# Gates of two mixtures of experts spread by DMA from one SBUF row, and relu and gate in one VectorE operation

## The chip, the cores and the metric

The kernel runs on one core of a Trainium2 chip. The metric is the device time of one execution in microseconds (us), from the start of the program to its end, as the median of several runs. The program is launched once and computes the whole tower, weights loaded from HBM included.

## What is computed

The reference is a language-model tower of four layers on 32 sequences of 128 tokens, 64 features wide. Each layer adds an attention-like part and a mixture of experts to the residual. The parts that matter here are the mixtures of the first and third layer:

```
def L0_ffn(x):                                  # first mixture: 16 experts, hidden 128, top 2
    v, i = top_k(x @ gate_w + gate_b, 2);  w = softmax(v)
    h = relu(x @ w1[e] + b1[e]);  o = h @ w2[e] + b2[e]         # for every expert e
    return layernorm(x + sum_k w[k] * o[i[k]]) * gamma + beta

def L2_ffn(x):                                  # third mixture: 8 experts, hidden 64, top 2
    p = softmax(x @ router_w.T);  rw, re = top_k(p, 2);  rw = rw / rw.sum()
    return x + sum_e combine[:, e] * (gelu(x @ w1[e] + b1[e]) @ w2[e] + b2[e])
```

The second mixture takes one of 32 experts, and the fourth a binary-gated product of signs. All is in float32. The kernel computes every expert for every token and multiplies by the gate, which is zero for those not chosen.

## The kernel before

The 32 sequences are cut into four units (u = 0 to 3) of eight sequences. A unit has two lanes of four tiles; a lane's 64 features lie on one half of the 128 partitions, and its 4 x 128 = 512 tokens along the free dimension (W = 512). Every unit has a PSUM tensor of its own with two banks, b0 and b1, and SBUF tensors h, xn, xT, fm, fm2, v, xs, big_a, hid, gs, g3.

Each engine runs the four units' programs interleaved. A program is a Python generator that yields before each step, and `in_order` takes the next step of the stream that the string `TURNS[engine]` names: s for setup, t for the later part of setup, 0 to 3 for the units. So the order on each engine is written out by hand, and an instruction that waits on a semaphore holds all behind it on that engine. SP has no such string: it issues the loads, then the four stores of `out` (L388).

**Gating** (`top2`, VectorE): 20 steps from the logits to the two weights on the chosen experts, then four more (L1229 to L1232) that split the float32 gates into three bf16 parts, which lie side by side in g3. TensorE turns them (L756), ScalarE copies the turned gates out of PSUM, once in bf16 into gTb (L566) and once in float32 into fm2 (L568); the latter is the moving operand of the bias matmul (L804 for the first mixture, L927 for the third), which starts the sum in b1. After it, row D * l + e of fm2 holds the gates of lane l and expert e (plus their parts in further rows).

**A mixture's item** is one expert (or, in the third mixture, one pair of experts with 64 hidden features each) of one lane. The first mixture has 32 items a unit, the third 8. Each goes through these steps:

- TensorE `up`: two matmuls into b0, with the high and low parts of the weights (L728, L729)
- ScalarE `hidden`: relu or gelu with bias from b0 into hid (L584)
- TensorE `replicate`: one bf16 matmul of a 0/1 selection with gTb into b0 (L767), which sums the three parts and puts this expert's gate on all 128 partitions (half of them for each of the two experts in the third mixture)
- VectorE `gated`: hid = b0 * hid (L1239)
- TensorE `down`, once both lanes of an expert are done: two matmuls into b1 (L735)

b0 serves both up and replicate, so the next item's `up` waits for `gated` of the one before (hid_gated). hid has two slots per lane (RING = 2).

Of the kernel before, what the change touches and what calls it, by code (L numbers as in the profile page):

```python
# [4 lines left out]
P = 128  # L5
D = 64
LANES = 2
# [6 lines left out]
RING = 2  # L14

# [12 lines left out]
SPLIT = 3  # L28
# [15 lines left out]
TURNS = {  # L44
    "POOL": (
        "sttttttttttttttttttttttttttttt01230102312300000111011222231332303230000100002111131122221132233323233300"
        "0000111112221232333233"
    ),
    "ACT": (
        "sssttt01020013112302233001001100102010220203011023310310103102210332102301201320130213021302130213021302"  # L50
        "13021302130213021302130213021302130213021301213201231020132013201231230232310023132102331201300210230011"
        "03020230303021031122131111012331202102213201213023232003323313232201133132321200301120303200312200301112"
        "03310110012232121233013210032123112030020323002030223010030110300033101010120101010221013101012023312012"
        "10130230123012312013023023123120131230231203201031231023021302103123120320120310213210230231031201231203"
        "20310312012312032031031201231203203103120120321323132121321323132121321323132121321321332232323322323232"
        "333333"
    ),
    "PE": (
        "stt00101023121302300012101100300000020022200000100011301031330010110101001021101220132001023310213012201"
        "23001230112013302130202130213102133021302021302131021330213020213021310213302130202130213102133021302021"  # L60
        "30213102133021302021302131021330213020213021310213302130202130213102130321323121121312332212311210321021"
        "03202131321321322102312332322323233232230230203313212130133333030102300202001201000130233300101310211012"
        "21111112312103230220213221231232213320132033330332321321212333332202010110030300300000202200000101031103"
        "31111101012110210212120123112321231203120322232033123022001300200130023323021003003001003233023000023003"
        "00101002000031002103110011003110011003101100110021131100210011011200112001122300122312210011322011300211"
        "33001223300112233001122330112230011233001223300223311223311223001123301122331002233112200332200311200331"
        "10223311002213300221133002231100233110223311220013322001122003321100322110332211002213300223311200331122"
        "03011220331122003312200331210033112203011220331122003312200331210033112203011220331122003312200331210033"
        "11220311220332211332213321133221132211332211332213321133221132211332211332213321133221132211332213322133"
        "23322322332233223323322322332233233233333333333"  # L70
    ),
    "DVE": (
        "stssstttttttttttttttttttttttttttttttt0100110123022132330023000110011100120000000000000012300000100000123"
        "11110111212101211101211113022132201231212103212220322222103322133033232323123230232312033333333133303321"
        "02301201320130123012301230123012301230123012301230123012301230123012301230123000120310020013201023102000"
        "13020012300001211310203102131102130012300000001212232113212032212111211131331232133133223213222020101102"
        "11332012333123312030230333022300322202020220302330111331333313000300000111001011212210211002100000001000"
        "00303223202312213212021200002331313121303013033312321210121310121210121211312013131203111221313021231210"
        "32121322022232222122230300310333232103232323200132303013300033303302130332330100201032111021301230112131"
        "11230112122321213022112312221303323212312103322333233012333231332023231330321032132013201320123012301230"  # L80
        "1230123012312312321323233"
# [23 lines left out]
CB = columns([("w2_0", E0 * D), ("b2_0", P), ("rank0", E0), ("rank1", E1), ("rank2", E2), ("b1_0", E0),  # L105
# [18 lines left out]
CBIN = columns([("sel0", LANES * E0), ("sel1", LANES * E1), ("sel2", LANES * E2), ("sum3", LANES * P),  # L124
                ("spots3", LANES * D), ("own3", E3)])
CSEL = columns([("sel0", LANES * E0), ("sel1", LANES * MT * P), ("sel2", LANES * MT * P), ("sum3", LANES * P),
# [3 lines left out]
def tower(nc, ids, emb_w, logs, wa, wb, wc, wd, wup, wrow, binary, ballots, out):  # L130
# [6 lines left out]
    with ExitStack() as ctx:  # L137
# [36 lines left out]
        def chosen(name, l, m):  # L174
            c = CSEL[name][0]
            if name == "sel0":
                return kbin[:, c + E0 * l + m:c + E0 * l + m + 1].broadcast_to([P, P])
            c += (CSEL[name][1] - c) // LANES * l + P * m
            return kbin[:, c:c + P]
# [28 lines left out]
        neg_half = sb("neg_half", [P, SEQS])  # L208

# [16 lines left out]
        def view(ap, a, n, **sizes):  # L226
# [20 lines left out]
        gh = [xT[u][:, SEQS * E1:SEQS * E1 + SEQS * E0 // 2].bitcast(BF16).rearrange("p (j e) -> p j e", e=E0)  # L247
              for u in units]
# [11 lines left out]
        ph = big_a[2][:, :, :].rearrange("p a (b s) -> p (a b) s", s=P)  # L260

        def cc(name, rows=P):
# [27 lines left out]
        c_ready = sem("c_ready")  # L290

# [25 lines left out]
        stored = signal("stored")  # L317

# [11 lines left out]
        (AC_R0, AC_V0, AC_EXPG0, AC_G0B, AC_G0, AC_F0, AC_Q1, AC_EXP1, AC_W1, AC_G1, AC_F1, AC_Q2, AC_K2, AC_Z2,  # L330
         AC_EXPG2, AC_G2B, AC_G2, AC_F2, AC_X3, AC_F3) = range(1, 21)
# [6 lines left out]
        R_M0, R_M2 = 1, 1 + LANES * E0  # L338
        DN_M0, DN_M1, DN_M2 = 1, 1 + E0, 1 + E0 + MT

        TOP2_STEPS, TOP1_STEPS, SPLIT_STEPS = 20, 7, 4
        PEAK2 = 14
        GATING_AT = {G_M0: 0, G_M1: TOP2_STEPS + SPLIT_STEPS, G_M2: TOP2_STEPS + SPLIT_STEPS + TOP1_STEPS}
        GATING_END = {G_M0: TOP2_STEPS + SPLIT_STEPS, G_M1: TOP2_STEPS + SPLIT_STEPS + TOP1_STEPS,
                      G_M2: 2 * (TOP2_STEPS + SPLIT_STEPS) + TOP1_STEPS}

        def norm_at(ln, part):
            return NORM_N * ln + part

# [24 lines left out]
        with nc.Block() as block:  # L374
            @block.sync
            def _(sp):
                sp.dma_start(ids_sb[:, :], ids).then_inc(ids_in, 16)
                sp.dma_start(ka[:, :], wa).then_inc(a_in, 16)
                for i in range(2):
                    cut = slice(HALF_RAW * i, HALF_RAW * (i + 1))  # L380
                    for part in (slice(0, D), slice(D, P)):
                        sp.dma_start(up_raw[i][part, :], wup[:, cut]).then_inc(up_in, 16)
                sp.dma_start(kb[:, :], wb).then_inc(b_in, 16)
                sp.dma_start(bin_raw, binary).then_inc(bin_in, 16)
                sp.dma_start(w3_raw, ballots).then_inc(w3_in, 16)
                for u in units:
                    sp.wait_ge(h_new[u], H_OUT)
                    sp.dma_start(out[u].rearrange("j p d -> p j d"), h[u][:, :, :]).then_inc(stored[u], 16)  # L388
                for u in units:
                    sp.wait_ge(stored[u], 16)  # L390

            @block.gpsimd
            def _(pool):
# [32 lines left out]
                def program(u):  # L426
# [5 lines left out]
                    def shift(base, free, beta):  # L432
                        yield
                        pool.wait_ge(h_new[u], base)
                        pool.wait_ge(pe_step[u], free)
                        if u == 0:
                            pool.wait_ge(rows_in, 16)
                        G.tensor_tensor(shifted[u], h[u][:, :, :], crow(beta), ALU.add).then_inc(pool_step[u], 1)
# [58 lines left out]
            def _(act):  # L497
# [18 lines left out]
                def later():  # L516
# [6 lines left out]
                    for name, each in (("sel0", 1), ("sel1", F1), ("sel2", F2), ("sum3", 1)):  # L523
# [15 lines left out]
                def program(u):  # L539
# [23 lines left out]
                    def turned_gates(step):  # L563
                        yield
                        act.wait_ge(pe_step[u], step)
                        act.activation(gTb[u], b1, ACT.Copy).then_inc(act_step[u], 1)  # L566
                        yield
                        act.activation(fm2[u][:, :], b1, ACT.Copy).then_inc(act_step[u], 1)  # L568

                    def hidden(i, m, first, down, bias, func):  # L570
                        yield
                        if first + i == Z_M0:
                            if u == 0:
                                act.wait_ge(b_in, 16)
                                act.wait_ge(b_ready, 2)
                            if u == 1:
                                act.wait_ge(bin_ready, 1)
                                act.wait_ge(w3_ready, 1)
                            if u >= 2:
                                act.wait_ge(up_ready, 2)  # L580
# [17 lines left out]
                    def gates0():  # L598
                        yield from exp_of_difference(G_M0)
                        yield from turned_gates(PE_G0)  # L600

                    gates = gates0()
                    for i in range(LANES * E0):
                        e = i // LANES
                        yield from hidden(i, e, Z_M0, DN_M0, cb("b1_0")[:, e:e + 1], ACT.Relu)
                        if i == 0:
                            yield from gates
# [947 lines left out]
```

## Time and profile before

| | |
|---|---|
| median of 3 runs | 737.31 us (733.14 to 738.37) |
| profiled execution | 734.02 us |
| its span, first to last instruction | 732.2 us |
| mean granted TensorE clock | 0.930 of full speed |
| moved by DMA | 7.46 MB |

The span is what the profile's rows divide. The 1.8 us between it and the execution's own time lie around the first and last instruction.

### The profile page before, as it was taken

What the parts mean: (1) busy time and instruction counts of PE and PEld (TensorE: products, weight loads), DVE (VectorE), ACT (ScalarE), POOL (GpSimd) and SP (SyncE); (2) the same over time, 40 slices, a digit from 0 to 9 for tenths busy, and PEclk for the clock granted to TensorE, in tenths of its full rate; (3) what the DMA queues carried; (4) which work ended last, traced back from release to release, by engine and by line L of the source; (5) the groups of instructions that cost most, each with busy time, mean ns of one, the idle gap of its engine ahead of it and who ended that gap; (6) DMA issues with size and microseconds to landing.
All of it is one profiled execution on the core that took longest, in us unless ns stands there. A gap on an engine that the chain in (4) does not pass through costs nothing.

```text
span 732.2 us, 8720 instructions
## 1 busy us (share of the span) xinstructions
PE 605.3 (83%) x3130; PEld 321.9 (44%) x3130; DVE 484.2 (66%) x947; ACT 389.5 (53%) x667; POOL 180.7 (25%) x146
## 2 busy tenths in 40 slices
PE   0009788999999998898999758678988899999995
PEld 0007643443444353456745444235444554444542
DVE  0796877655454769876686998779789953333321
ACT  0234424544455545442466535454454469999984
POOL 6763011100000304341043347323224420000000
PEclk9999668999999999997899987778999989999998
DMA  9300000000000000000000000000000000000001
GB/s 211 98 13 1 1 1 0 1 0 1 1 0 1 0 2 1 2 1 2 1 0 1 1 0 0 1 0 1 0 1 1 1 0 1 1 0 1 16 14 29
DMA packets 6842, 7.46 MB, mean 10 GB/s; under 512 B 5136, under 2 KB 5392, under 8 KB 6800
## 3 DMA queue, kind: packets, MB, share of 16 engines
q1 hardware_dynamic: 5200, 4.42, 2.3%
q10 hardware_dynamic: 576, 1.45, 0.9%
q0 software_dynamic: 1024, 1.05, 0.7%
q8 instruction: 24, 0.39, 0.2%
q14 instruction: 18, 0.15, 0.1%
HBM read 5.87 MB, written 1.05 MB: 9 GB/s over the span
## 4 chain that ended last, share of the span: by engine, by line
PE 61%; DVE 23%; ACT 8%; issue 5%; DMA 2%; POOL 1%; SPq 0%; DVEq 0%; ACTq 0%
PE ps L735 11%; PE ps L1006 9%; PE ps L984 7%; PE ps L728 6%; PE ps L729 4%; PE ps L767 4%; ACT hid L584 3%; PE ps L858 3%; DVE hid L1239 3%; DMA hid<-wup 2%; PE ps L723 2%; DVE total L1139 2%; DVE xn L1142 2%; PE ps L995 2%; DVE xs L1176 2%
## 5 line engine op out<-in xcount | busy, mean ns | idle before, releaser
L1239 DVE TENSOR_TENSOR hid<-ps,hid 128x512 f32<-128x512 f32 x160 | 105.2, 686 | 73.4 <-PE ps L767 72.9
L683 ACT ACTIVATE hid<-ps 128x512 bf16<-128x512 f32 x256 | 134.4, 618 | 30.4 <-PE ps L1006 28.2
L584 ACT ACTIVATE hid<-ps,kb 128x512 f32<-128x512 f32 x128 | 82.4, 685 | 95.5 <-PE ps L729 95.4
L1006 PE MATMUL ps<-xs,w3z 128*128 128x512 f32 x256 | 118.9, 536 | 5.5 <-ACT hid L683 3.7
L430 POOL TENSOR_TENSOR inv_std<-var,neg_half 128x8 f32<-128x8 f32 x44 | 75.6, 1720 | 174.5 <-DVE var L1148 174.2
L728 PE MATMUL ps<-xs,up_hi 128*128 128x512 f32 x192 | 98.5, 513 | 14.3 <-DVE hid L1239 12.2
L984 PE MATMUL ps<-hid,kbin 128*128 128x512 bf16 x256 | 100.2, 394 | 0.2 <-ACT hid L683 0.2
L1430 DVE TENSOR_TENSOR xs<-ps,big_a 128x512 fp32r<-128x512 f32 x64 | 43.8, 689 | 70.3 <-PE ps L995 70.2
L729 PE MATMUL ps<-xs,up_lo 128*128 128x512 f32 x192 | 79.3, 413 | 0.0
L584 ACT ACTIVATE hid<-ps,kd 128x512 f32<-128x512 f32 x64 | 43.6, 686 | 58.1 <-PE ps L729 30.9
L767 PE MATMUL ps<-xT,kbin 128*128 128x512 bf16 x160 | 58.9, 401 | 15.5 <-ACT hid L584 15.4
L728 PEld LDWEIGHTS ps<-xs,up_hi 128*128 128x128 f32 x192 | 37.7, 197 | 72.5 <-issue 34.2
L735 PE MATMUL ps<-hid,kb 128*64 128x512 f32 x256 | 69.3, 635 | 0.0
L1006 PEld LDWEIGHTS ps<-xs,w3z 128*128 128x128 f32 x256 | 49.9, 196 | 31.4 <-ACT hid L683 17.1
L723 PE MATMUL ps<-ka,xn 128*128 128x128 f32 x144 | 26.7, 318 | 33.9 <-DVE xn L1154 33.8
L984 PEld LDWEIGHTS ps<-hid,kbin 128*128 128x128 bf16 x256 | 24.8, 97 | 47.9 <-issue 39.9
L545 ACT ACTIVATE sq<-xn 128x512 f32<-128x512 f32 x44 | 27.6, 628 | 33.2 <-DVE xn L1142 33.1
L443 POOL TENSOR_TENSOR v<-xn,krow 128x512 f32<-128x512 f32 x8 | 11.3, 1414 | 133.2 <-DVE xn L1142 133.2
L767 PEld LDWEIGHTS ps<-xT,kbin 128*128 128x128 bf16 x160 | 14.1, 99 | 66.8 <-ACT hid L584 47.0
L729 PEld LDWEIGHTS ps<-xs,up_lo 128*128 128x128 f32 x192 | 38.3, 199 | 4.2 <-issue 1.4
L723 PEld LDWEIGHTS ps<-ka,xn 128*128 128x128 f32 x144 | 20.3, 164 | 42.9 <-issue 31.2
L735 PE MATMUL ps<-hid,kd 128*64 128x512 f32 x128 | 37.8, 677 | 1.0 <-ACT hid L584 0.8
(249 smaller groups left out, 984.8 us busy)
## 6 DMA issues: line engine op xcount, KB each, us to landing
hid<-wup SPq DMA_DIRECT2D x4, 391.0 KB, 13.3
out<-h SPq DMA_DIRECT2D x4, 256.0 KB, 2.3
kd<-wd ACTq DMA_DIRECT2D x1, 911.0 KB, 12.9
kb<-wb SPq DMA_DIRECT2D x1, 885.0 KB, 16.8
sq<-emb_w,ids_sb POOLq DMA_INDIRECT x32, 3.0
ka<-wa SPq DMA_DIRECT2D x1, 320.0 KB, 3.5
krow<-wrow ACTq DMA_DIRECT2D x1, 312.0 KB, 5.6
hid<-ballots SPq DMA_DIRECT2D x1, 256.0 KB, 17.1
```

What stands on the lines that cost most here:

```text
L430: G.tensor_tensor(inv_std[u][:, :], var[u][:, :], neg_half[:, :], ALU.pow).then_inc(norm_rstd[u], 1)
L584: act.activation(hid[u][:, i % LANES, m % RING, :], b0, func, bias=bias).then_inc(hid_made[u], 1)
L683: act.activation(sg[u][:, n % SUMS, :], b0, ACT.Sign).then_inc(s_made[u], 1)
L723: last = pe.transpose(b0[:, tile(t)], pair(xn[u], t), ident)
L728: pe.matmul(b0, up_hi[:, a:a + P], xs[u][:, l, :], start=True, stop=False)
L729: return pe.matmul(b0, up_lo[:, a:a + P], xs[u][:, l, :], start=False, stop=(name != "w1_1"))
L735: last = pe.matmul(ps[u][half(l), 1, :], weights, hid[u][:, l, m % RING, :], start=False, stop=stop)
L767: pe.matmul(b0, chosen(name, l, m), gTb[u], start=True, stop=True).then_inc(rep_made[u], 1)
L984: pe.matmul(b1, chosen("sum3", n // BLOCKS % LANES, 0), sg[u][:, n % SUMS, :], start=(n == 0), stop=(n == LANES * GROUPS * BLOCKS - 1)).th ...
L1006: pe.matmul(b0, w3z[:, j, 2 * b:2 * (b + 1), :].rearrange("p i o -> p (i o)"), xs[u][:, l, :], start=True, stop=True).then_inc(w_made[u], 1)
L1239: V.tensor_tensor(to, b0, to, ALU.mult).then_inc(hid_gated[u], 1)
L1430: V.tensor_tensor(xs[u][:, l, :], b0, big_a[u][:, l, :], ALU.mult).then_inc(u_made[u], 1)
```

## The change

Five edits go together:

- SP gets a program for each unit and an order of its own in TURNS. For every item of the first mixture it issues one DMA that reads one row of fm2 (512 floats in one partition) and writes it to all 128 partitions of a slot; in the third mixture two DMAs, each to 64 partitions. A unit has four slots (SLOTS = 4): the two lanes of big_a, fm and xT, each with a semaphore of its own. The DMA waits until the item four earlier has been gated.
- `replicate` goes, and with it sel0 and sel2 in the constants, the bf16 copy gTb of these two mixtures, and the four splitting steps.
- In the first mixture ScalarE's relu goes: VectorE computes max(b0, -b1) * gate from PSUM and the slot into hid (`gated0`). Since relu(z + b) = max(z, -b) + b, the missing b1 * gate, carried through w2, is added to the bias b2 once in the setup (two float32 matmuls into ps[2], three VectorE operations and two small additions; b2_ready). In the third mixture (`gated2`) gelu stays on ScalarE, and VectorE multiplies hid by the slot in SBUF, so the next `up` waits for ScalarE alone.
- GpSimd's `shift` after the first mixture also waits for the last four gates.
- All orders in TURNS are written anew. Steps of the units now stand between the steps of the setup.

The diff, cut:

```
+SLOTS = 4
-SPLIT = 3
...
+        slots = [[big_a[u][:, 0, :], big_a[u][:, 1, :], fm[u][:, :], xT[u][:, :]] for u in units]
...
+                    def spread_gates(first, i, step, source, per):
+                        yield
+                        if i == 0:
+                            sp.wait_ge(act_step[u], step)
+                        if i >= SLOTS:
+                            sp.wait_ge(hid_gated[u], first + i - SLOTS)
+                        n = P // per
+                        for k in range(per):
+                            sp.dma_start(slots[u][i % SLOTS][n * k:n * (k + 1), :],
+                                         fm2[u][source + k:source + k + 1, None, :].broadcast_to([1, n, W])
+                                         ).then_inc(gate_in[u][i % SLOTS], 16)
+
+                    for i in range(LANES * E0):
+                        yield from spread_gates(HG_M0, i, AC_G0, D * (i % LANES) + i // LANES, 1)
+                    for i in range(LANES * MT):
+                        yield from spread_gates(HG_M2, i, AC_G2, D * (i % LANES) + 2 * (i // LANES), 2)
...
-                        act.activation(gTb[u], b1, ACT.Copy).then_inc(act_step[u], 1)
-                        yield
                         act.activation(fm2[u][:, :], b1, ACT.Copy).then_inc(act_step[u], 1)
...
+                    pe.wait_ge(b_in, 16)
+                    for i in range(2):
+                        last = pe.matmul(ps[2][:, i, :], cb("b1_0t"), kb[:, a + W * i:a + W * (i + 1)], start=True, stop=True)
+                    last.then_inc(fold_made, 1)
...
-                    def replicate(name, l, m):
-                        pe.matmul(b0, chosen(name, l, m), gTb[u],
-                                  start=True, stop=True).then_inc(rep_made[u], 1)
...
                         if i:
-                            pe.wait_ge(hid_gated[u], R_M0 + i - 1)
+                            pe.wait_ge(hid_gated[u], HG_M0 + i - 1)
                         up("w1_0", e, l).then_inc(z_made[u], 1)
                         if i == 0:
                             yield from gates
-                        yield
-                        pe.wait_ge(hid_made[u], Z_M0 + i)
-                        replicate("sel0", l, e)
...
-                            pe.wait_ge(hid_gated[u], R_M2 + i - 1)
+                            pe.wait_ge(hid_made[u], HM_M2 + i - 1)
...
-                    def gated(i, m, made, first):
-                        yield
-                        dve.wait_ge(hid_made[u], made + i)
-                        dve.wait_ge(rep_made[u], first + i)
-                        to = hid[u][:, i % LANES, m % RING, :]
-                        V.tensor_tensor(to, b0, to, ALU.mult).then_inc(hid_gated[u], 1)
+                    def gated0(i):
...
+                        dve.wait_ge(z_made[u], Z_M0 + i)
+                        dve.wait_ge(gate_in[u][i % SLOTS], gate_landed(HG_M0, i))
+                        if e >= RING:
+                            dve.wait_ge(down_done[u], DN_M0 + e - RING)
+                        V.scalar_tensor_tensor(hid[u][:, l, e % RING, :], b0, floor0[:, e:e + 1], slots[u][i % SLOTS],
+                                               ALU.max, ALU.mult).then_inc(hid_gated[u], 1)
+
+                    def gated2(i):
+                        m, l = divmod(i, LANES)
+                        yield
+                        dve.wait_ge(hid_made[u], HM_M2 + i)
+                        dve.wait_ge(gate_in[u][i % SLOTS], gate_landed(HG_M2, i))
+                        to = hid[u][:, l, m % RING, :]
+                        V.tensor_tensor(to, slots[u][i % SLOTS], to, ALU.mult).then_inc(hid_gated[u], 1)
```

## Rows read from the trace of the kernel before

**Rows 1.** The page: busy time of each engine, and the chain by engine.

```profile
PE 605.3 (83%) x3130; PEld 321.9 (44%) x3130; DVE 484.2 (66%) x947; ACT 389.5 (53%) x667; POOL 180.7 (25%) x146
...
PE 61%; DVE 23%; ACT 8%; issue 5%; DMA 2%; POOL 1%; SPq 0%; DVEq 0%; ACTq 0%
```

**Rows 2.** Stretches: from:to, length, busy by engine, then clock, DMA share, GB/s.

```profile
core 0: us, PE busy (x) PEld busy (x) DVE busy (x) ACT busy (x) POOL busy (x), PEclk, DMA share, GB/s
...
90.00:140.00 50.00, 43.24 (x154) 20.12 (x153) 36.63 (x102) 20.97 (x36) 7.10 (x5) 0.83 0.00 1
140.00:240.00 100.00, 98.49 (x390) 41.55 (x390) 49.90 (x79) 48.65 (x77) 1.28 (x1) 1.00 0.00 1
...
450.00:560.00 110.00, 89.04 (x361) 45.00 (x361) 92.04 (x185) 52.76 (x82) 37.02 (x26) 0.88 0.00 1
```

**Rows 3.** Chain that ended last, 197.7 to 208.2 us: start, length, what.

```profile
197.82 1.87 PE ps L735 x8
...
202.29 0.39 PE ps L767
202.68 0.23 PE ps L728
...
205.76 0.23 PE ps L767
...
207.00 0.76 PE ps L767 x3
...
208.22 1.87 PE ps L735 x8
```

**Rows 4.** Costliest groups of the page, and spread and place of some.

```profile
L1239 DVE TENSOR_TENSOR hid<-ps,hid 128x512 f32<-128x512 f32 x160 | 105.2, 686 | 73.4 <-PE ps L767 72.9
...
L584 ACT ACTIVATE hid<-ps,kb 128x512 f32<-128x512 f32 x128 | 82.4, 685 | 95.5 <-PE ps L729 95.4
...
L767 PE MATMUL ps<-xT,kbin 128*128 128x512 bf16 x160 | 58.9, 401 | 15.5 <-ACT hid L584 15.4
...
L767 PE MATMUL ps<-xT,kbin x160: 378/390/650, 91.5 to 556.3; 128*128 128x512 bf16 x160
...
L735 PE MATMUL ps<-hid,kb x256: 592/592/1117, 99.8 to 306.4; 128*64 128x512 f32 x128
...
L804 PE MATMUL ps<-fm,kb x8: 590/592/1061, 89.8 to 141.0; 128*128 128x512 f32 x8
...
L927 PE MATMUL ps<-fm,kd x8: 592/592/937, 444.7 to 516.7; 128*128 128x512 f32 x8
```

**Rows 5.** VectorE groups by shape, a splitting step, ScalarE's two copies.

```profile
L1142 DVE SCALAR_TENSOR_TENSOR xn<-total,h 128x512 f32<-128x512 f32 x32 | 23.3, 728 | 0.7
...
L1232 DVE TENSOR_TENSOR g<-g,xT x8: 216/254/316, 86.4 to 512.6; 128x128 f32<-128x128 f32 x4, 128x64 f32<-128x64 f32 x4
...
88.37 0.60 ACT L566 ACTIVATE xT<-ps 128x512 bf16<-128x512 f32 x1 [3.83 <-PE ps L756]
```

**Rows 6.** DMA that stores out, on SP: issue in ns, time to landing.

```profile
L388 SPq DMA_DIRECT2D out<-h x4: 372/381/403, 684.8 to 729.4; - x4
...
out<-h SPq DMA_DIRECT2D x4, 256.0 KB, 2.3
```

**Rows 7.** Stretches of the loading phase; the last three columns: clock, DMA share, GB/s.

```profile
4.00:6.00 2.00, 0.80 (x2) 0.50 (x2) 0.09 (x1) 0.28 (x1) 1.39 (x3) 1.00 0.89 169
...
14.00:18.00 4.00, 0.00 (x0) 0.00 (x0) 0.00 (x0) 0.00 (x0) 2.87 (x4) 1.00 1.06 215
21.00:22.00 1.00, 0.00 (x0) 0.00 (x0) 1.00 (x4) 1.00 (x1) 0.69 (x2) 1.00 1.08 383
...
hid<-wup SPq DMA_DIRECT2D x4, 391.0 KB, 13.3
...
krow<-wrow ACTq DMA_DIRECT2D x1, 312.0 KB, 5.6
hid<-ballots SPq DMA_DIRECT2D x1, 256.0 KB, 17.1
```

More of the change, by code:

```diff
@@ L290, in tower @@
         c_ready = sem("c_ready")
+        fold_made = sem("fold_made")
+        fold_step = sem("fold_step")
+        b2_ready = sem("b2_ready")
         gathered = signal("gathered")
@@ L317, in tower @@
         stored = signal("stored")
+        gate_in = [[sem(f"gate_in_{u}_{s}") for s in range(SLOTS)] for u in units]
         (LN_A0, LN_M0, LN_IN0, LN_A1, LN_M1, LN_A2, LN_IN2, LN_OUT2, LN_M2, LN_A3, LN_M3) = range(11)
@@ L337, in tower, with gate_landed @@
         Z_M0, Z_M1, Z_M2 = 1, 1 + LANES * E0, 1 + LANES * (E0 + MT)
-        R_M0, R_M2 = 1, 1 + LANES * E0
+        HM_M1, HM_M2 = 1, 1 + LANES * MT
+        HG_M0, HG_M2 = 1, 1 + LANES * E0
         DN_M0, DN_M1, DN_M2 = 1, 1 + E0, 1 + E0 + MT
-        TOP2_STEPS, TOP1_STEPS, SPLIT_STEPS = 20, 7, 4
+        TOP2_STEPS, TOP1_STEPS = 20, 7
         PEAK2 = 14
-        GATING_AT = {G_M0: 0, G_M1: TOP2_STEPS + SPLIT_STEPS, G_M2: TOP2_STEPS + SPLIT_STEPS + TOP1_STEPS}
-        GATING_END = {G_M0: TOP2_STEPS + SPLIT_STEPS, G_M1: TOP2_STEPS + SPLIT_STEPS + TOP1_STEPS,
-                      G_M2: 2 * (TOP2_STEPS + SPLIT_STEPS) + TOP1_STEPS}
+        GATING_AT = {G_M0: 0, G_M1: TOP2_STEPS, G_M2: TOP2_STEPS + TOP1_STEPS}
+        GATING_END = {G_M0: TOP2_STEPS, G_M1: TOP2_STEPS + TOP1_STEPS, G_M2: 2 * TOP2_STEPS + TOP1_STEPS}
         def norm_at(ln, part):
             return NORM_N * ln + part
+        GATE_DMAS = {HG_M0: 1, HG_M2: 2}
+        def gate_landed(first, i):
+            earlier = 16 * LANES * E0 // SLOTS if first == HG_M2 else 0
+            return earlier + 16 * GATE_DMAS[first] * (i // SLOTS + 1)
         def half(l):
@@ L376, in _ @@
             def _(sp):
[L377 to L384, printed above, removed]
@@ L385, in _, with setup @@
-                sp.dma_start(w3_raw, ballots).then_inc(w3_in, 16)
-                for u in units:
+                def setup():
+                    yield
+                    sp.dma_start(ids_sb[:, :], ids).then_inc(ids_in, 16)
+                    sp.dma_start(ka[:, :], wa).then_inc(a_in, 16)
+                    for i in range(2):
+                        cut = slice(HALF_RAW * i, HALF_RAW * (i + 1))
+                        for part in (slice(0, D), slice(D, P)):
+                            sp.dma_start(up_raw[i][part, :], wup[:, cut]).then_inc(up_in, 16)
+                    sp.dma_start(kb[:, :], wb).then_inc(b_in, 16)
+                    sp.dma_start(bin_raw, binary).then_inc(bin_in, 16)
+                    sp.dma_start(w3_raw, ballots).then_inc(w3_in, 16)
@@ new lines, in later, with program @@
+                def later():
+                    yield
+                def program(u):
+                    def spread_gates(first, i, step, source, per):
+                        yield
+                        if i == 0:
[11 more added lines that the diff above has]
+                        yield from spread_gates(HG_M2, i, AC_G2, D * (i % LANES) + 2 * (i // LANES), 2)
+                    yield
@@ L387, in _ @@
                     sp.wait_ge(h_new[u], H_OUT)
                     sp.dma_start(out[u].rearrange("j p d -> p j d"), h[u][:, :, :]).then_inc(stored[u], 16)
+                in_order("SP", setup(), later(), [program(u) for u in units])
                 for u in units:
@@ L435, in shift @@
                         pool.wait_ge(pe_step[u], free)
+                        if beta == "be0":
+                            for slot in range(SLOTS):
+                                pool.wait_ge(gate_in[u][slot], gate_landed(HG_M0, LANES * E0 - SLOTS + slot))
                         if u == 0:
@@ L522, in later @@
                     act.wait_ge(bin_in, 16)
-                    for name, each in (("sel0", 1), ("sel1", F1), ("sel2", F2), ("sum3", 1)):
+                    for name, each in (("sel1", F1), ("sum3", 1)):
                         (a, b), (s, e) = CSEL[name], CBIN[name]
@@ L596, in program @@
                     yield from turned_parts(X_M0)
[L598 to L607, printed above, removed]
+                    yield from exp_of_difference(G_M0)
+                    yield from turned_gates(PE_G0)
                     yield
@@ L698, in later @@
                     yield
+                    pe.wait_ge(b_in, 16)
+                    a = CB["w2_0"][0]
+                    for i in range(2):
+                        last = pe.matmul(ps[2][:, i, :], cb("b1_0t"), kb[:, a + W * i:a + W * (i + 1)], start=True, stop=True)
+                    last.then_inc(fold_made, 1)
+                    yield
                     pe.wait_ge(a_in, 16)
@@ L717, in turn_norm @@
                             pe.wait_ge(a_in, 16)
+                        if u == 2 and ln == LN_A0:
+                            pe.wait_ge(fold_step, 2)
                         if u == 3 and ln == LN_A0:
@@ L821, in program @@
                     yield
-                    pe.wait_ge(hid_gated[u], R_M0 + LANES * E0 - 1)
+                    pe.wait_ge(hid_gated[u], HG_M0 + LANES * E0 - 1)
                     down("w2_0", E0 - 1, True)
@@ L1063, in exponential @@
                         then(V.tensor_tensor(dst, p, ex_i[:, 0:n].bitcast(F32), ALU.mult))
+                    yield
+                    dve.wait_ge(b_in, 16)
+                    V.tensor_scalar(floor0[:, :], cb("b1_0"), -1.0, None, ALU.mult)
+                    dve.wait_ge(fold_made, 1)
+                    own = cb("own0")
+                    for i in range(2):
+                        V.tensor_tensor(fold[:, i, :, :], ps[2][:, i, :].rearrange("p (e d) -> p e d", d=D),
+                                        own[:, 8 * i:8 * (i + 1)][:, :, None].broadcast_to([P, 8, D]),
+                                        ALU.mult).then_inc(fold_step, 1)
+                    dve.wait_ge(fold_step, 2)
+                    V.tensor_reduce(fold_sum[:, :], fold.rearrange("p i e d -> p d (i e)"), X, ALU.add).then_inc(fold_step, 1)
+                    dve.wait_ge(fold_step, 3)
+                    a = CB["b2_0"][0]
+                    for l in lanes:
+                        bias = kb[half(l), a + D * l:a + D * (l + 1)]
+                        V.tensor_tensor(bias, bias, fold_sum[half(l), :], ALU.add).then_inc(b2_ready, 1)
                     yield
@@ L1213, in top2 @@
                         l1, l2, diff, e, den, p1, p2 = (gs[u][:, i, :] for i in (0, 1, 3, 4, 5, 6, 7))
-                        parts = [g3[u][:, :, E * i:E * (i + 1)] for i in range(SPLIT)]
-                        short = gh[u][:, :, 0:E]
                         yield from copy_logits(use, E)
@@ L1234, in gated @@
[L1234 to L1239 removed]
+                        yield from gating_step(lambda: V.tensor_tensor(g3[u][:, :, 0:E], w1, w2, ALU.add), *zeroed)
+                    def gated0(i):
+                        e, l = divmod(i, LANES)
+                        yield
+                        if i == 0:
+                            dve.wait_ge(b2_ready, 2)
+                            if u == 0:
+                                dve.wait_ge(b_ready, 2)
+                            if u == 1:
+                                dve.wait_ge(bin_ready, 1)
+                                dve.wait_ge(w3_ready, 1)
+                            if u >= 2:
+                                dve.wait_ge(up_ready, 2)
+                        dve.wait_ge(z_made[u], Z_M0 + i)
[4 more added lines that the diff above has]
+                                               ALU.max, ALU.mult).then_inc(hid_gated[u], 1)
@@ L1260, in program @@
                             dve.wait_ge(waves, 1)
+                        if u == 3 and l == 0:
+                            dve.wait_ge(b2_ready, 2)
                         dve.wait_ge(pe_step[u], PE_S0)
@@ L1269, in program @@
                     for i in range(LANES * E0):
-                        yield from gated(i, i // LANES, Z_M0, R_M0)
+                        yield from gated0(i)
                     yield
@@ L1383, in program @@
                     for i in range(LANES * MT):
-                        yield from gated(i, i // LANES, Z_M2, R_M2)
+                        yield from gated2(i)
                     yield
```

108 lines of the change are left out of this document (45 added, 63 removed).

## The prediction, written before the change was run

> **What bounds the kernel now.** First I read the page's shares of busy time: TensorE 605.3 of 732.2 us, VectorE 484.2, ScalarE 389.5, and in the chain that ended last TensorE has 61% [rows 1]. Then the stretches, because a mean hides stages: from 140 to 240 us, the middle of the first mixture, TensorE is busy 98.49 of 100 us, while between 450 and 560 us (third mixture with the last layer's start) it is at 89 of 110, and the DMA engines stand at 0.00 in all of them [rows 2]. Last the chain itself in one period of the steady part: the same four down matmuls (x8 in the records) return at 197.82 and 208.22 us, so 10.4 us for 8 items (an item is one expert of one lane of one unit; four units, two lanes), 1.30 us each. Inside it each replicate matmul (L767) takes 0.23 us of the chain where it runs behind another (0.76 for three) and 0.39 where it stood waiting for ScalarE's relu [rows 3]. So the first mixture is TensorE's, and VectorE (8 x 0.686 = 5.5 us of 10.4) and ScalarE (8 x 0.685) have room [rows 3, 4].
>
> **What is taken away.** 128 replicate matmuls of the first mixture and 32 of the third: 160 records, 58.9 us of overlapping busy time, 160 x 0.23 = 37 us of TensorE's chain [rows 3, 4]. With them go 128 relu copies on ScalarE (82.4 us busy, hidden today) [rows 4], and four VectorE steps and one ScalarE copy in each of eight gatings (0.25 us for a step, 2.3 us per gating with the copy of about 0.6, partly hidden) [rows 5]. The VectorE operation that takes relu and gate together is not in the trace; nearest are the same engine's tensor_tensor on one PSUM and one SBUF operand, 0.686 us, and a scalar_tensor_tensor of 128x512, 0.728 us [rows 4, 5]. I take 0.70; even 0.73 x 8 = 5.8 us fits in the period.
>
> **What is added.** One gate is one row of 512 floats, written to 128 partitions: 128 x 2 KB = 262,144 bytes per item, 128 items in the first mixture and 32 in the third, 42 MB where the whole kernel now moves 7.5. All of them go through SP's queue in a written-out order, each waiting until VectorE has used the slot four items earlier. SP's own time is no bound: its out DMA takes 0.38 us to issue [rows 6], 192 x 0.38 = 73 us over hundreds. A gate's latency of 2 to 3 us (2.3 us for the 256 KB of out [rows 6]) would be hidden too, since four slots a unit and four units keep up to 16 gates ahead.
>
> Throughput is the question, and it decides this prediction. To stay behind TensorE, whose item would shrink to 1.30 - 0.23 = 1.06 us, the gates need 262,144 / 1.06 = 247 GB/s. Three stretches of the loading phase show what the 16 engines deliver [rows 7]. From 21 to 22 us, rows into all 128 partitions (binary and ballots, 2 KB a row like ours): 383 GB/s at a DMA share of 1.08, 24 GB/s an engine. From 14 to 18 us almost only wup is under way, into 64 partitions at a time, with rows of 6 KB: 215 GB/s at a share of 1.06. The engines are as busy, longer rows should go no slower, and yet each moves about half. So what limits there is the way into the memory: 64 partitions offer half of what 128 do, and two engines queue for one way. With 16 ways for 128 partitions and 8 for 64, a way carries 215 / 8 = 27 GB/s; by the whole-width load it is at least 383 / 16 = 24. The source of every gate is one partition: all 128 rows of a gate are read from it, through one way. I find nothing in the trace that reads SBUF so, and nothing that would widen that way.
>
> The price of one gate is then 262,144 / 27,000 = 9.7 us, or 10.9 at 24 GB/s, against 1.06 us of TensorE. Lane 0 reads partition e and lane 1 partition 64 + e, and SP's order mostly alternates them; if two neighbours in the queue overlapped fully, two ways would work at once and a gate would cost 4.9 us. Each engine takes its 8 rows of a gate and then 8 of the next, and its rows barely overlap (shares of 1.06 and 1.08 [rows 7]), so all 16 are mostly at the same gate; some reading ahead across the border there must be. I take 7.5 us, between the ends and nearer to one way than to two (35 GB/s).
>
> The Trainium skill states this as a rule (SBUF — State Buffer, Door 1: The DMA port swizzle): partitions share 16 ports of about 27 GB/s, partitions 0..63 reach only 8 of them, and a load into partitions 0..3 was measured at 27.6 GB/s. The trace agrees on the half: 215 GB/s [rows 7]; that a read of one partition is held the same way no run here shows. By 27.6 for every gate it would be 9.5 us a gate and about 1,920 us in all.
>
> **The sum**, against the profiled execution, 734.0 us (span 732.2 and 1.8 around it; the median of the runs shown is 737.3). Unit 0's first gates are ready at 89.8 [rows 4]; two gating steps' worth of work less and units 0 and 1 started before the constants are done could bring this forward, the folding of the bias (two fp32 matmuls, three VectorE operations of about 0.7 us) could push it back some 3 us: I take 85, with 65 to 93 as ends. First mixture: 128 x 7.5 = 960 us in place of 89.8 to 306.4. What follows its last down matmul stays, 732.2 - 306.4 = 426 us, because the orders are written out and no engine may pass its wait. The third mixture's 32 gates, 240 us, take the place of the 112 us from its first bias matmul at 444.7 to its last replicate at 556.7 [rows 4]: +128. Sum 85 + 960 + 426 + 128 + 2 = 1,601. VectorE waits for the landed gate; behind that wait stand all of VectorE's later steps for the other units, TensorE's next up matmul of the unit (it waits for hid_gated), SP's next gate, and GpSimd's shift, so nothing fills the time. Nothing of the 37 us taken from TensorE is seen any more; its clock, which already falls to a mean of 0.83 in a stretch with gaps (90 to 140 us [rows 2]), will fall to the lower level during the waits, and even matmuls at 1.2 GHz (1.12 us for a down matmul where it takes 0.59 [rows 4]) fit into 7.5 us an item.
>
> The ends: two ways at once, 85 + 624 + 426 + (156 - 112) + 2 = 1,181; one way at 24 GB/s, 85 + 1,402 + 426 + (351 - 112) + 2 = 2,154. One way at 27 gives 1,961. Work of the early units that slides under the waits, and an earlier start, can take another 100 off the low end.
>
> **Rivals.** *The engines read a single row as fast as they write a tile* (the other side). Then 383 GB/s [rows 7] makes 0.68 us a gate, under the 1.06 us of TensorE, and it decides as soon as the single row is read at over 247 GB/s. TensorE's period is 10.4 - 1.9 = 8.5 us, 16 periods save 30 us, the third mixture's 32 x 0.23 another 7, and the earlier start and shorter gating about 12: 734 - 49 = 685 us, between 660 and 715. The Trainium skill speaks for it in one place (DMA: Bandwidth & Descriptors, Where 436 GB/s comes from): for SBUF to SBUF the fabric's 435 GB/s binds; no run here shows such a copy. Against it: the halved rate of the 64-partition loads.
>
> *A shared source costs only a factor of two.* Between 4 and 6 us mostly krow is loaded, one row of HBM spread over 128 partitions: 169 GB/s at a share of 0.89 [rows 7]. At that rate a gate takes 1.55 us, the first mixture 198 us against 217 now, its end moves from 306 to 283, which would be 711 us; with something lost in the ramp I put 715 (700 to 735). For it: it is the only spread row in the trace. Against it: HBM has many ways to the same bytes, a partition has not.
>
> *The DMA doesn't spread.* If the leading one of the source pattern kept the copy on one engine, that engine's 24 GB/s [rows 7] would give 10.9 us a gate, the forecast's upper end; I count it there.
>
> **How the numbers follow.** Forecast 0.84 (1,600 us; its range, from the ends above, 1,080 to 2,160); rows read at full rate 0.10 (685); factor of two 0.05 (715); something else near today's time 0.01. The range given is the forecast's own, which leaves out the 0.15 of the fast cases. A difference under 1% can't be told from none here. Faster by over 1%: 0.14, within 1%: 0.02, slower: 0.84.
>
> **What would show it.** Right: in the first mixture DMA share near 1 at only 27 to 54 GB/s, VectorE's idle time before the new operation ended by the gate's DMA, a landing time per gate of tens of us (several queue), TensorE idle for most of it at the lower clock, and 42 MB more in the queue of SP. Wrong: a DMA rate over 200 GB/s there and TensorE's period at about 8.5 us (the first rival), or 160 to 170 GB/s with a period near 12 us for 8 items (the second). The sum is off in size if the rate is not 35 GB/s; each gate's price then shows as the mixture's length over 128.

## The result and the profile after

The changed kernel takes 1,323.01 us (median of 4 runs, 1,319.26 to 1,324.92) against 736.64 us before (4 runs, 733.14 to 738.37): 1.797 times as long, 95% interval 1.789 to 1.804. The profiled execution took 1,324.92 us, its span is 1,323.1. Executions of one program can differ by a per cent or two: of the whole-tile kernel below, the one whose trace is shown was such a slow one (714.59 us) and is left out of its ratio.

The page of the changed kernel, its busy times, 40 slices of 33 us and chain, answers to [rows 1]:

```profile
PE 716.9 (54%) x2951; PEld 370.2 (28%) x2974; DVE 490.5 (37%) x921; ACT 302.8 (23%) x529; POOL 178.5 (13%) x146
...
PE   1652654233444334453324489886345523789998
...
PEclk9656666556655666555655685897655666599999
DMA  6068888888888888888888800005848888300001
GB/s 167 13 33 55 56 56 56 56 56 56 53 50 56 38 49 48 55 39 42 46 41 38 40 2 1 0 1 23 40 21 40 40 40 32 20 1 1 1 2 31
...
DMA 35%; SPq 28%; PE 21%; DVE 7%; issue 5%; POOL 2%; ACT 1%; another core or an unknown queue 0%; DVEq 0%; ACTq 0%
```

Where TensorE had 61% of the chain, the gate DMAs and the queue that issues them have 63%. The slices say how: the DMA engines are busy at 8 tenths through nearly all of the first mixture and most of the third, and they move 56 GB/s, later about 40. The same 8 tenths go with both rates, so the busy share doesn't give the rate here.

Stretches of the changed kernel (columns as in [rows 2]; the last three are clock, DMA share, GB/s), which answer to [rows 2] and [rows 7]:

```profile
72.00:300.00 228.00, 104.40 (x303) 47.17 (x302) 71.94 (x177) 16.19 (x29) 3.27 (x2) 0.61 0.85 54
630.00:760.00 130.00, 49.31 (x116) 19.44 (x116) 27.98 (x44) 4.92 (x8) 7.55 (x5) 0.58 0.84 41
905.00:1142.00 237.00, 106.88 (x322) 59.45 (x324) 94.07 (x187) 52.47 (x79) 44.05 (x29) 0.61 0.78 36
1142.00:1323.00 181.00, 167.40 (x706) 86.64 (x718) 85.18 (x122) 139.32 (x271) 19.74 (x13) 0.95 0.03 7
```

The first and last of the instructions that mark the stages (answers for one line or tile; ns min/median/max, then first and last start), beside [rows 4] and [rows 6]:

```profile
L825 PE MATMUL ps<-fm,kb x8: 1055/1061/1220, 73.6 to 231.9; 128*128 128x512 f32 x8
...
L761 PE MATMUL ps<-hid,kb x256: 592/1061/1117, 97.9 to 766.5; 128*64 128x512 f32 x128
...
L945 PE MATMUL ps<-fm,kd x8: 590/826/1220, 903.7 to 1035.4; 128*128 128x512 f32 x8
...
L1285 DVE TENSOR_TENSOR hid<-xT,hid x8: 683/692/693, 935.0 to 1142.2; 128x512 f32<-128x512 f32 x8
...
L410 SPq DMA_DIRECT2D big_a<-fm x96: 463/4591/7559, 72.7 to 1107.4; - x96
...
DMA to landing us min/median/max: 6.9/15.5/26.0
```

| stage | before | after | difference |
|---|---|---|---|
| start to the first bias matmul (L804; L825) | 89.8 | 73.6 | -16.2 |
| to the last down matmul of the first mixture | 216.6 | 692.9 | +476.3 |
| to the third mixture's first bias matmul | 138.3 | 137.2 | -1.1 |
| to its last gate (+0.4 or +0.7 for its length) | 112.0 | 239.2 | +127.2 |
| to the end of the span | 175.5 | 180.2 | +4.7 |
| span | 732.2 | 1,323.1 | +590.9 |

So 604 us come from the two stages in which gates are spread, and no other stage changed by more than 16.2. A gate of the first mixture costs 692.9 / 128 = 5.4 us, one of the third 239.2 / 32 = 7.5.

A stretch of the timeline of the changed kernel, in the first mixture (start, length, engine, line; in brackets idle time and what ended it):

```profile
298.28 5.31 SPq L410 DMA_DIRECT2D big_a<-fm  x1
303.64 9.06 SPq L410 DMA_DIRECT2D fm<-fm  x2
308.94 0.75 DVE L1276 SCALAR_TENSOR_TENSOR hid<-ps,floor,big_a 128x512 f32<-128x512 f32 x1 [13.42 <-DMA big_a<-fm]
309.74 0.29 PEld L754 LDWEIGHTS ps<-xs,up_hi 128*128 128x128 f32 x1 [11.51 <-DVE hid L1276]
```

VectorE waits 13.42 us for a gate, TensorE's next up matmul waits for VectorE. An issue on SP lasts 4.6 us in the median where it took 0.38 before [rows 6]. One gate per 5.4 us that lands 15.5 us after its issue began means about three under way at a time, the one that SP is still issuing among them, not the 16 that the slots would allow.

### The profile page after: what moved, and what is told of

Its sections match the earlier page's. It is cut to its first block, busy times and chain, and to the rows that moved or that the text cites. A ratio compares the mean times of both kernels' runs of the same rounds, so it can differ in the third digit from the quotient of the medians.

```text
span 1323.1 us, 8323 instructions
## 1 busy us (share of the span) xinstructions
PE 716.9 (54%) x2951; PEld 370.2 (28%) x2974; DVE 490.5 (37%) x921; ACT 302.8 (23%) x529; POOL 178.5 (13%) x146
## 4 chain that ended last, share of the span: by engine, by line
DMA 35%; SPq 28%; PE 21%; DVE 7%; issue 5%; POOL 2%; ACT 1%; another core or an unknown queue 0%; DVEq 0%; ACTq 0%
SPq L410 28%; DMA big_a<-fm 17%; DMA fm<-fm 12%; DMA xT<-fm 6%; PE ps L1022 5%; PE ps L1000 4%; PE ps L761 2%; PE ps L876 1%; PE ps L1011 1%; POOL sq L431 1%; PE ps L754 1%; DVE hid L1276 1%; DMA sq<-emb_w,ids_sb 1%; PE ps L749 1%; PE ps L755 1%
## 5 line engine op out<-in xcount | busy, mean ns | idle before, releaser
L754 PE MATMUL ps<-xs,up_hi 128*128 128x512 f32 x192 | 131.3, 684 | 391.1 <-DVE hid L1276 387.0
L754 PEld LDWEIGHTS ps<-xs,up_hi 128*128 128x128 f32 x192 | 49.7, 259 | 514.1 <-DVE hid L1276 472.0
L1276 DVE SCALAR_TENSOR_TENSOR hid<-ps,floor,big_a 128x512 f32<-128x512 f32 x64 | 47.8, 750 | 299.1 <-DMA big_a<-fm 186.9
L761 PE MATMUL ps<-hid,kb 128*64 128x512 f32 x256 | 105.8, 937 | 6.2 <-DVE hid L1276 6.1
L755 PE MATMUL ps<-xs,up_lo 128*128 128x512 f32 x192 | 104.4, 544 | 0.0
L1276 DVE SCALAR_TENSOR_TENSOR hid<-ps,floor,xT 128x512 f32<-128x512 f32 x32 | 24.0, 749 | 118.0 <-DMA xT<-fm 70.8
L475 POOL TENSOR_TENSOR fm<-h,krow 128x512 f32<-128x512 f32 x8 | 10.3, 1292 | 422.6 <-DMA xT<-fm 422.6
L1276 DVE SCALAR_TENSOR_TENSOR hid<-ps,floor,fm 128x512 f32<-128x512 f32 x32 | 23.9, 750 | 102.8 <-DMA fm<-fm 62.7
L755 PEld LDWEIGHTS ps<-xs,up_lo 128*128 128x128 f32 x192 | 54.1, 282 | 3.9 <-issue 1.8
L1285 DVE TENSOR_TENSOR hid<-big_a,hid 128x512 f32<-128x512 f32 x16 | 11.5, 721 | 93.4 <-DMA big_a<-fm 93.4
```

What stands on the lines that cost most here:

```text
L754: pe.matmul(b0, up_hi[:, a:a + P], xs[u][:, l, :], start=True, stop=False)
L755: return pe.matmul(b0, up_lo[:, a:a + P], xs[u][:, l, :], start=False, stop=(name != "w1_1"))
L761: last = pe.matmul(ps[u][half(l), 1, :], weights, hid[u][:, l, m % RING, :], start=False, stop=stop)
L1276: V.scalar_tensor_tensor(hid[u][:, l, e % RING, :], b0, floor0[:, e:e + 1], slots[u][i % SLOTS], ALU.max, ALU.mult).then_inc(hid_gated[u], 1)
```

## The experiments

Three theories stood at the start. Theory 1 is the prediction's: all bytes of a gate are read from one partition, which can be read through one way of 27 to 28 GB/s, shared with its neighbours. Theory 2: SP's queue or the DMAs' issue is the limit, wherever the bytes come from. Theory 3: a source row that is repeated is slow by itself.

**Read the whole tile in place of one row.**

```
-  fm2[u][source + k:source + k + 1, None, :].broadcast_to([1, n, W])
+  fm2[u][n * k:n * (k + 1), :]
```

> Every gate DMA moves the same bytes to the same slots at the same places in SP's order, but reads its own partition's row in each partition (the whole tile) and not one row: the gates are no longer those of the expert, all else is computed as before. Theory 1 (a partition is read through one way of about 28 GB/s, and the gates of the two lanes share two): nothing is left of the wait, a gate costs 262,144 bytes / 383 GB/s = 0.7 us, and the kernel comes out below the one before: 737 less 37 us of replicate matmuls and up to 25 us of earlier start and shorter gating, 675 to 705 us. Theory 2 (SP's queue or the DMA's issue is the limit: L410 takes 4.6 us in the median to issue and stands with 28% in the chain): 160 gates in 192 DMAs stay as slow, about 1,320 us.

Measured: 702.0 us (median of 4, 698.73 to 714.59; 698.9 for the three that the ratio counts); before 736.0; ratio 0.949 (0.942 to 0.957), which is 37 us. The same 160 gates in the same 192 DMAs, and the loss is gone. One stretch of this run in its first mixture, and SP's issue line:

```profile
140.00:240.00 100.00, 97.72 (x512) 46.94 (x510) 72.83 (x118) 7.08 (x12) 9.42 (x7) 0.97 0.57 216
...
L410 SPq DMA_DIRECT2D big_a<-fm x96: 461/465/1322, 75.2 to 509.3; - x96
...
DMA to landing us min/median/max: 2.2/2.3/4.3
```

TensorE is busy 97.72 of 100 us again while 216 GB/s go by at a DMA share of 0.57; the issue takes 0.465 us and a gate lands in 2.3. Theory 2 is out: the same DMAs in the same queue issue ten times as fast when the source is a whole tile, so the long issue follows from slow gates ahead of it. VectorE's new operation takes 0.74 to 0.75 us, where 0.70 was taken.

**Read a row of one group of four partitions.**

```
-  spread_gates(HG_M0, i, AC_G0, D * (i % LANES) + i // LANES, 1)
+  spread_gates(HG_M0, i, AC_G0, i // LANES % 4, 1)              # third: 2 * (i // LANES) % 4
```

> The row that each gate DMA reads is moved to partitions 0 to 3 for both lanes and all experts: wrong gates, same bytes, same number of DMAs, one way into the memory. Theory 1: all gates at 28 to 31 GB/s, 8.5 to 9.4 us each. The first mixture's 691 us become 1,090 to 1,200, the third's 237 become 270 to 300: 1,323 + 400 to 510 + 35 to 65, so 1,760 to 1,900 us. Theory 2 (queue or issue), and theory 3 (a repeated source row is slow by itself, wherever it lies): no change, 1,323 us.

Measured: 1,965.5 us (one run). From 200 to 1,000 us:

```profile
200.00:1000.00 800.00, 191.52 (x518) 71.00 (x518) 81.70 (x143) 7.22 (x12) 8.10 (x6) 0.53 0.89 27
...
L410 SPq DMA_DIRECT2D big_a<-fm x96: 463/9695/9739, 75.6 to 1736.3; - x96
```

27 GB/s, 9.7 us a gate: one way, as 215 / 8 had it in the prediction. The time is 65 us above the upper end of what was expected because I had put 28 to 31 GB/s. The same repeated rows, only at other partitions, cost 640 us more: theory 3 is out. Units stand at different experts here: counted in SP's order, 93 of the 127 pairs of neighbours in the first mixture read different rows of the four. That this helps nothing shows that the four share a way.

**Read every gate from another group of four.**

```
+  source = 4 * (issued[0] // 2 % 8) + D * (issued[0] % 2) - k      # k is added again below
+  issued[0] += 1
```

> The row read is taken from another group of four partitions with every DMA, 16 groups in turn (wrong gates, same bytes and DMAs). A gate lands 16 us after issue at one gate per 5.4 us, so three gates are under way at once. Theory 1 with gates overlapping as far as their ways differ: three ways, 84 GB/s, 3.1 us a gate; the first mixture 400 us in place of 691, the third no longer bound (112 in place of 237): about 910 us, 850 to 1,000. Theory 1 with only two neighbours overlapping: 56 GB/s everywhere, 4.7 us, first mixture 600, third 150: about 1,145. Theories 2 and 3: 1,323 us.

Measured: 1,144.9 us (one run), the second of the two answers that theory 1 allowed. From 100 to 600 us:

```profile
100.00:600.00 500.00, 243.37 (x711) 98.73 (x709) 119.12 (x203) 16.38 (x27) 15.55 (x11) 0.59 0.89 58
```

58 GB/s with 16 different groups in turn, 2.1 times the 27 of one way: about two neighbours in the queue overlap, and no more at this size of DMA.

**The same with right results: rows of the experts four partitions apart.**

```
-  V.tensor_tensor(g3[u][:, :, 0:E], w1, w2, ALU.add)
+  V.tensor_tensor(apart(u, E), own_way(w1), own_way(w2), ALU.add)   # expert e in column 4 * (e % 8) + e // 8
-  spread_gates(HG_M0, i, AC_G0, D * (i % LANES) + i // LANES, 1)
+  spread_gates(HG_M0, i, AC_G0, D * (i % LANES) + 4 * (i // LANES % 8) + i // LANES // 8, 1)
...
-  spread_gates(HG_M2, i, AC_G2, D * (i % LANES) + 2 * (i // LANES), 2)
+  spread_gates(HG_M2, i, AC_G2, D * (i % LANES) + 8 * (i // LANES), 2)         # and its second DMA reads row + 4 * k
```

> The same idea with the right results: the gates of the 16 experts are written four columns apart in g3 (expert e to column 4 * (e % 8) + e // 8), so that their rows in fm2 lie in different groups of four partitions, and the bias rows are laid out to match. Units at different experts now mostly read different ways, units at experts that are equal mod 8 still collide. Theory 1: a little above the run with 16 groups in turn, 900 to 1,100 us. Theories 2 and 3: 1,323 us. One VectorE operation per gating writes with a stride, under 0.1 us each.

Measured: 1,157.1 us (1,151.19 to 1,164.16), ratio to before 1.569 (1.556 to 1.582). It ran at 57 GB/s from 100 to 600 us, and it is within 12 us of the run with 16 groups in turn. It lies above the 900 to 1,100 that I wrote for it, since that was counted from the three-way branch. Its stages:

```profile
L761 PE MATMUL ps<-hid,kb x256: 592/1061/1117, 100.3 to 675.8; 128*64 128x512 f32 x128
...
L945 PE MATMUL ps<-fm,kd x8: 592/666/1221, 813.8 to 910.7; 128*128 128x512 f32 x8
...
L1291 DVE TENSOR_TENSOR hid<-xT,hid x8: 683/692/1755, 837.3 to 969.9; 128x512 f32<-128x512 f32 x8
```

The 166 us below the changed kernel are what collisions cost there, and about half lies in each mixture. The first mixture, from its first bias matmul at 75.9 us, takes 600 us in place of 693: counted in the changed kernel's SP order, 16 of 127 pairs of neighbours read one group of four, most of them late (54 GB/s at first, 41 at the end), and here none. The third takes 157 us in place of 239: there the two DMAs of one gate always read neighbouring rows of one group, so 34 of 63 pairs collide (36 GB/s), and here none.

**Smaller DMAs.**

```
+  source = 4 * (issued[0] // 2 % 8) + D * (issued[0] % 2) - k
+  issued[0] += 1
...
-  spread_gates(HG_M0, i, AC_G0, D * (i % LANES) + i // LANES, 1)
+  spread_gates(HG_M0, i, AC_G0, D * (i % LANES) + i // LANES, 4)    # four DMAs of 32 partitions, each from another group
```

> Timing only, wrong gates: as the run with 16 groups in turn (1,145 us, 58 GB/s), but every gate of the first mixture in four DMAs of 32 partitions each, each from another group of partitions. It asks how the engines overlap two ways. If it is by bytes read ahead (about one gate, 16 KB an engine), four small DMAs of 4 KB an engine fit where one stood, four to five ways work at once, 112 GB/s or more, 2.3 us a gate, 128 gates 300 us: about 840 us. If only two DMAs overlap, whatever their size, it stays at 58 GB/s and 1,145 us. SP's issue, 0.46 us each, allows 1.85 us a gate.

Measured: 995.6 us (one run). Its first mixture from 100 to 500 us:

```profile
100.00:500.00 400.00, 239.80 (x784) 99.39 (x782) 135.85 (x228) 18.32 (x30) 20.60 (x14) 0.69 0.90 79
```

79 GB/s, 3.3 us a gate: between the two answers. That is the rate of about three ways (2.9 times 27), so the overlap is neither a fixed two DMAs nor simply the bytes of one gate. What sets it stays open; no run here looks inside the engines.

**The third mixture alone freed.**

```
+  (fm2[u][n * k:n * (k + 1), :] if per == 2 else
+   fm2[u][source + k:source + k + 1, None, :].broadcast_to([1, n, W]))
```

> Only the third mixture's gate DMAs read the whole tile (its gates wrong), the first mixture's read one row as in the changed kernel. This divides the loss. If each mixture loses what its gates' length says, the third's 237 us (905 to 1,142) become about the 100 us of the run in which all gates read the whole tile (429 to 528): 1,323 less 125 to 140, 1,185 to 1,200 us, and the first mixture keeps 480 us of loss. Against it: if the two losses are not additive (work that slid under the first one's waits comes back), over 1,250.

Measured: 1,186.4 us (one run), 137 us less than the changed kernel. In its trace the third mixture takes 110 us (892.5 to 1,002.0), as before, 130 less than in the changed kernel, and the first mixture, which the edit leaves alone, still takes 682 us of 693. Nothing of the third's gain is lost elsewhere, so the losses add.

**Only the replicate matmuls removed, from the kernel before.**

```
-  replicate("sel0", l, e)          # and sel2; gates left out
-  dve.wait_ge(rep_made[u], first + i)
```

> The kernel before with its own orders and its relu on ScalarE, without the 160 replicate matmuls: VectorE multiplies hid by the up matmul's result that still lies in b0 (gates left out of the first and third mixture). It gives the price of these matmuls by themselves. By the prediction's sum 160 x 0.23 = 37 us: about 700 us. If the earlier start and the shorter gating gave the larger part of what the run with whole-tile gates gained (736 to 702), it stays above 715.

Measured: 705.9 us (699.89 to 709.11), ratio 0.958 (0.949 to 0.967). The chain of this run shows the steady period (start, length, what):

```profile
190.64 1.87 PE ps L735 x8
...
197.63 1.01 PE ps L735 x4
...
199.31 1.87 PE ps L735 x8
```

8.67 us for 8 items where it was 10.4 [rows 3]; the prediction had 8.5. The removal alone is worth 28 us by the medians and 31 by the ratio, of the 37 that the run with whole-tile gates gained by its ratio. The earlier start, the shorter gating and the joined relu bring at most a few us on top; the two intervals overlap, so it isn't shown that they bring any. The first bias matmul starts at 76.0 us in the whole-tile run and at 90.7 here, the last down matmul of the first mixture at 278.0 and 284.3: more than half of the earlier start is gone by then.

**Spread from HBM.** The one spread row of the trace before came from HBM at 169 GB/s [rows 7], the price of the prediction's second rival. So ScalarE's queue stores the turned gates there, and SP reads the rows from there:

```
+  spread_from = nc.dram_tensor("gates_out", [UNITS, 2, P, W], F32, kind="Internal").ap()
...
+  act.dma_start(spread_from[u, use], fm2[u][:, :]).then_inc(gates_out[u], 16)      # after turned_gates
...
-  sp.wait_ge(act_step[u], step)
+  sp.wait_ge(gates_out[u], 16 if per == 1 else 32)
-  fm2[u][source + k:source + k + 1, None, :].broadcast_to([1, n, W])
+  spread_from[u, per - 1, source + k:source + k + 1, :].broadcast_to([n, W])
```

> Right results, all orders as in the changed kernel. ScalarE's queue stores the turned gates (256 KB per unit and mixture) in HBM, and SP's gate DMAs read their row from there and not from SBUF. Theory 1 says that only the way into one SBUF partition is short, so the rate is that of krow, the only row spread from HBM in the traces: 169 GB/s, 1.55 us a gate, 198 us for 128, about as long as the first mixture takes without any limit (75 to 276). The store adds 2.3 us and its wait to each unit's first gate: 700 to 740 us. Rival: a hot row in HBM is as slow as one in SBUF; krow landed 5.6 us after its issue for 312 KB, 57 GB/s if all of that was its own time: 4.7 us a gate and about 1,150 us.

Measured: 711.4 us (709.87 to 715.07) against 734.4, ratio 0.969 (0.961 to 0.977). It beats both kernels. Its first mixture, SP's issue, VectorE's new operation, and the store:

```profile
140.00:240.00 100.00, 95.56 (x508) 45.37 (x508) 72.82 (x116) 6.99 (x12) 9.60 (x7) 0.98 0.73 223
160.00:180.00 20.00, 20.00 (x82) 9.41 (x78) 12.80 (x19) 0.00 (x0) 0.00 (x0) 1.00 1.01 315
...
L413 SPq DMA_DIRECT2D big_a<-gates_out x96: 319/438/2095, 77.0 to 511.3; - x96
...
DMA to landing us min/median/max: 2.7/3.4/11.3
...
L1282 DVE SCALAR_TENSOR_TENSOR hid<-ps,floor,xT x32: 740/744/753, 105.2 to 276.2; 128x512 f32<-128x512 f32 x32
...
L609 ACTq DMA_DIRECT2D gates_out<-fm x8: 326/327/336, 75.0 to 497.3; - x8
```

223 GB/s, the first mixture's last gate multiplied in at 276.2 us and its last down matmul started at 278.8, where it was 306.4 before, and TensorE at 95.56 of 100 us: the gates are behind TensorE again. The 711.4 is 9 us above the run that read the whole tile, and by the two ratios (0.969 and 0.949) it is 14. The store lands in 2.0 us, and VectorE waited once in the first mixture for a gate's DMA, 3.0 us. The traces don't show the 9 us in the gates' stages: the last down matmul of the first mixture starts at 278.8 us here and 278.0 there, the third's last gate at 527.3 and 527.4. Where they come from stays open.

## Why the prediction was right

The direction, the mechanism and the size held: 1,323 within 1,080 to 2,160, and 277 us below the 1,600 forecast. Step by step:

- **TensorE bounds the first mixture, and the replicate matmuls are worth 37 us.** Mechanism right; 28 to 31 us measured.
- **One way for one partition, 27 GB/s, from the halved rate of the loads into 64 partitions.** Right to the digit: 27 GB/s in the run held to one group, and its 1,965.5 us is the sum that the prediction gave for one way at 27, 1,961. The step from 64 partitions of a load to one partition of a read was an extrapolation, and it is now shown. The Trainium skill (SBUF — State Buffer, Door 1: The DMA port swizzle) says that four neighbouring partitions share one of 16 ports of about 27 GB/s; this case's 27 GB/s from partitions 0 to 3 agrees, for reads.
- **7.5 us a gate, between one way and two.** This is the mis-sized term: in the first mixture it was 5.4 us, 49 GB/s on average. The reason given for leaning to one way, that all 16 engines are mostly at the same gate, was wrong: neighbours on different ways overlap almost wholly (58 GB/s with 16 groups in turn, against 27 for one). A gate costs 600 / 128 = 4.7 us without collisions, and the 16 pairs of neighbours in one group make 5.4 of it. This term alone is 960 - 693 = 267 of the 277 us. For the third mixture the same 7.5 was right by luck, 239 us against 240: there the two DMAs of one gate read one group, which the prediction didn't consider; with these rows apart a gate took 157 / 32 = 4.9 us.
- **The start at 85 us** came at 73.6, within 65 to 93.
- **The rest stays as it was, written orders being passed by nobody:** 137.2 + 180.2 = 317.4 us against 313.8.
- **Where it would show.** DMA share near 1 at 27 to 54 GB/s: 0.85 at 54. Landing in tens of us: 15.5. The lower clock: a mean of 0.61, and down matmuls with a median of 1.06 us where it was 0.59 [rows 4]. That the slots keep up to 16 gates ahead was wrong, about three were under way, though in a stage bound by its rate this doesn't enter the sum.
- **The rivals.** *Full rate for a single row* would have given 685; with the limit taken away the whole-tile run took 702 us, so what it said of TensorE roughly held and what it said of the single row didn't. Of the 12 us that it counted for earlier start and shorter gating at most 6 show (37 us less 31). (The four steps and the copy of [rows 5] add up to 1.6 us a gating, not 2.3.) *A factor of two for a shared source* was put at 715 us: false for SBUF. With HBM as the source the last experiment took 711.4, but this is no proof of that rival's rate: it ran at 223 GB/s with TensorE as the bound and not at 169 with the gates as the bound. *The DMA doesn't spread* is out: one gate on one engine, three under way, would keep 3 of the 16 engines busy, and the share was 0.85.

## What to carry to other kernels

Before a value is spread by DMA, ask from how many partitions its bytes are read, not how many they are written to: rows of one group of four partitions came at 27 GB/s, rows of different groups in turn at 58, a whole tile at 216 without being the bound. A detour over HBM, 2 us for the store, gave the same spread rows at 223 GB/s. And before work is taken from the bounding engine, look in a trace for the rate that its replacement needs, from the same source and in the same shape: the prediction put that rate at 247 GB/s, and the trace before had no read of this kind.

## What was unexpected in the hardware

- Two 256 KB DMAs that follow each other in one queue and read different groups of four partitions overlap almost wholly (58 GB/s against 27), and no more than about two do when 16 groups take turns; with DMAs a quarter as large it was 79 GB/s.
- With about three 256 KB gates under way each further issue on SP lasted about as long as one gate took, 4.6 us in the median in the changed kernel and 9.7 in the run held to one group, against 0.465 where gates went by fast. SP had nothing else to do here; that an engine with other work would stand still for that time is likely and was not tried.
- Rows of 2 KB in HBM, each read 128 times by its DMA, came at 223 GB/s in a stretch in which TensorE set the pace, and at 315 GB/s in 20 us of it.
